# A first block of 128 tokens, another order of the DMA queue, and eight matmuls on zeros in an attention layer with feed-forward

### Which function is being tuned?

```
q = (x @ wq.T + bq).reshape(b, h, t, d)      # k and v in the same way
q, k = rope(q), rope(k)                      # (re*c - im*s, re*s + im*c)
scores = einsum('bhqd,bhkd->bhqk', q, k) / sqrt(d)
p = softmax(scores)
o = einsum('bhqk,bhkd->bhqd', p, v).transpose(0, 2, 1, 3).reshape(b, t, m)
x = layernorm(x + o @ wo.T + bo)
x = layernorm(x + relu(x @ W1[1] + b1[1]) @ W2[1] + b2[1])
```

### What was edited?

The first 64 tokens of each half of sequence 0 (128 in all) are loaded, transposed, projected, split on VectorE and taken through a small DRAM tensor ahead of everything else, and the slot of group 0 is filled from them. The other groups of sequence 0 are read in two pieces (64 tokens of each half, then 128). On the sync engine's queue each `rows_to_slot(g)` comes ahead of the transfers of later sequences, which are spread over the groups. Part writes go in one DMA for each part (terms reordered to make that possible). The rotation factor is made on VectorE from rows broadcast to all partitions, without a matmul; the bias of v is added by GpSimd instead of by a matmul. Late projections on TensorE are cut in halves and spread over steps 0 to 13, and those of v for sequences 2 and 3 come at steps 21 and 29. Eight bf16 matmuls of 128 x 512 on zeros stand at the head of TensorE's program. The feed-forward weights and biases are loaded later.

```diff
+FIRST = 64
 SC = 8 * NG
+WARM = 8
...
+        first_dram = nc.dram_tensor("first_dram", (2, 128, TERMS, 2 * FIRST), BF16, kind="Internal").ap()
...
+            for u in range(2):
+                sp.dma_start(x_first[FIRST * u:FIRST * u + FIRST], x[0, HALF * u:HALF * u + FIRST]).then_inc(ld_first, 16)
             for i, t in enumerate((rot_cos, rot_sin)):
                 row = min(T, t.shape[0] - 1)
-                sp.dma_start(rot[:, i], t[row:row + 1]).then_inc(ld_small, 16)
+                sp.dma_start(rot[:, i], t[row].partition_broadcast(128)).then_inc(ld_rot, 16)
+            load_x(0)
             for i, t in enumerate((bq, bk)):
                 sp.dma_start(bqk[:, i:i + 1], t.rearrange("(p o) -> p o", o=1)).then_inc(ld_small, 16)
-            sp.dma_start(bv_row[:], bv.rearrange("(o p) -> o p", o=1)).then_inc(ld_bv, 16)
-            load_x(1)
-            sp.dma_start(w_nat[:, 3], wo).then_inc(ld_wo, 16)
-            load_x(2)
-            load_x(3)
-            for i, w in enumerate((bo, b2[E_SEL])):
-                sp.dma_start(bias_bc[:, i], w.partition_broadcast(128)).then_inc(ld_bias, 16)
-
-            def parts_out(tensor, parts, dram, b, part, out):
-                for t0, n in (Q_RUNS if tensor == "q" else K_RUNS)[part]:
-                    sp.dma_start(dram[b, :, t0:t0 + n],
-                                 parts[:, b, part - 1].unsqueeze(1).to_broadcast([128, n, T])).then_inc(out[b], 16)
-
-            def write_q(b):
-                sp.wait_ge(qf_ok, 2 * b + 2)
-                parts_out("q", q_parts, q_dram, b, 1, q_out)
-                sp.wait_ge(q_split, 3 * b + 2)
-                parts_out("q", q_parts, q_dram, b, 2, q_out)
-                sp.wait_ge(q_split, 3 * b + 3)
-                parts_out("q", q_parts, q_dram, b, 3, q_out)
-
-            def write_k(b):
-                sp.wait_ge(kf_ok, 2 * b + 2)
-                parts_out("k", k_parts, k_dram, b, 1, k_out)
-                sp.wait_ge(k_split, 3 * b + 2)
-                parts_out("k", k_parts, k_dram, b, 2, k_out)
-                sp.wait_ge(k_split, 3 * b + 3)
-                parts_out("k", k_parts, k_dram, b, 3, k_out)
+            for b in range(1, B):
+                load_x(b)
...
+            def part_out(dram, parts, terms, i, out):
+                sp.dma_start(dram[:, terms[i]], parts.unsqueeze(1).to_broadcast([128, N_TERMS[i], parts.shape[-1]]))\
+                  .then_inc(out, 16)
+
+            def write_first():
+                for i in range(3):
+                    for qk, terms in enumerate((Q_TERMS, K_TERMS)):
+                        sp.wait_ge(first_split, (1, 3, 4)[i])
+                        part_out(first_dram[qk], parts_first[:, i, qk], terms, i, first_out)
+
+            def read_first():
+                sp.wait_ge(first_out, 96)
+                sp.wait_ge(all_fill, 2)
+                for qk, whole in enumerate((q_all, k_all)):
+                    for u in range(2):
+                        sp.dma_start(whole[U1 * u:U1 * u + KS, 0, :, 0:FIRST],
+                                     first_dram[qk].rearrange("(c d) t n -> (d t) c n", d=DK)[:, :, FIRST * u:FIRST * u + FIRST])\
+                          .then_inc(qk_first, 16)
+
+            def write_qk(b):
+                for i in range(3):
+                    if i:
+                        sp.wait_ge(q_split, 3 * b + i + 1)
+                    else:
+                        sp.wait_ge(q_part, b + 1)
+                    part_out(q_dram[b], q_parts[:, b, i], Q_TERMS, i, q_out[b])
+                    if i:
+                        sp.wait_ge(k_split, 3 * b + i + 1)
+                    else:
+                        sp.wait_ge(k_part, b + 1)
+                    part_out(k_dram[b], k_parts[:, b, i], K_TERMS, i, k_out[b])
...
-            write_q(0)
-            write_k(0)
-            sp.wait_ge(all_fill, 2)
-            read_back(0, 0, 64, qk_first)
-            read_back(0, 64, HALF, qk_in[0])
+            write_first()
+            read_first()
+            write_qk(0)
+            read_back(0, FIRST, 2 * FIRST, qk_second)
+            read_back(0, 2 * FIRST, HALF, qk_in[0])
             write_v(0)
             read_v(0)
-            sp.dma_start(w1_sb[:], w1[E_SEL]).then_inc(ld_ffn, 16)
-            sp.dma_start(w2_sb[:], w2[E_SEL].rearrange("(m p) n -> p m n", p=128)).then_inc(ld_ffn, 16)
-            for m in range(2):
-                sp.dma_start(b1_sb[:, m:m + 1], b1[E_SEL, 128 * m:128 * m + 128].rearrange("(p o) -> p o", o=1)).then_inc(ld_ffn, 16)
-            write_k(1)
-            write_q(1)
-            sp.wait_ge(all_fill_1, 2)
-            read_back(1, 0, HALF, qk_in[1])
-            write_v(1)
-            read_v(1)
             for g in range(NG):
                 rows_to_slot(g)
-                if g in (0, 1):
-                    write_k(g + 2)
-                    write_q(g + 2)
-                    write_v(g + 2)
-                    read_v(g + 2)
-                if g == 2:
-
-                    sp.wait_ge(slot_0, 1)
+                if g == 0:
+                    write_qk(1)
+                    for i, w in enumerate((bo, b2[E_SEL])):
+                        sp.dma_start(bias_bc[:, i], w.partition_broadcast(128)).then_inc(ld_bias, 16)
+                elif g == 1:
+                    sp.wait_ge(all_fill_1, 2)
+                    read_back(1, 0, HALF, qk_in[1])
+                    write_v(1)
+                elif g == 2:
+                    read_v(1)
+                    write_qk(2)
+                    sp.dma_start(w1_sb[:], w1[E_SEL]).then_inc(ld_ffn, 16)
+                    sp.dma_start(w2_sb[:], w2[E_SEL].rearrange("(m p) n -> p m n", p=128)).then_inc(ld_ffn, 16)
+                    for m in range(2):
+                        sp.dma_start(b1_sb[:, m:m + 1], b1[E_SEL, 128 * m:128 * m + 128].rearrange("(p o) -> p o", o=1))\
+                          .then_inc(ld_ffn, 16)
+                elif g == 3:
+
+                    sp.wait_ge(q_slot_0, 1)
                     sp.wait_ge(slots_first, 3)
                     read_back(2, 0, HALF, qk_in[2])
-                if g == 6:
+                    write_v(2)
+                elif g == 4:
+                    read_v(2)
+                    write_qk(3)
+                elif g == 5:
+                    write_v(3)
+                elif g == 6:
                     sp.wait_ge(qk_refilled, G)
                     read_back(3, 0, HALF, qk_in[3])
+                elif g == 7:
+                    read_v(3)
                 if g >= 10 and (g - 10) % 4 == 0:
...
+            pool.memset(q_all[:, 0].rearrange("p c n -> p (c n)").bitcast(F32), 0.0).then_inc(all_fill, 1)
...
+            def add_bv(b):
+                pool.wait_ge(v_copied, b + 1)
+                pool.tensor_tensor(v_nat[:, b], v_nat[:, b],
+                                   bv_perm[:].unsqueeze(1).to_broadcast([128, TILES, D]), ALU.add).then_inc(v_nat_ok, 1)
...
+            pool.wait_ge(bv_ok, 1)
             split_qk(1)
-            pool.wait_ge(v_in[0], 64)
+            add_bv(0)
+            add_bv(1)
+            pool.memset(k_all[:, 1].rearrange("p c n -> p (c n)").bitcast(F32), ONES).then_inc(all_fill_1, 1)
+            pool.memset(q_all[:, 1].rearrange("p c n -> p (c n)").bitcast(F32), 0.0).then_inc(all_fill_1, 1)
+            pool.wait_ge(consts_ok, 2)
             pool.wait_ge(v_zero, 1 + G)
-            for q in range(G):
-                ins = copy_v(q, 0)
-            ins.then_inc(v_zero, 1)
-            pool.wait_ge(consts_ok, 2)
             for g in range(NG):
                 split_max(g)
-                if g in (0, 2):
-                    split_qk(2 + g // 2)
-                if g == 1:
-                    pool.wait_ge(ld_bias, 16 * N_BIAS)
-                    for b in range(B):
-                        pool.wait_ge(xT_ps_ok, b + 1)
-                        pool.tensor_tensor(x_nat[:, b], x_nat[:, b], bias_bc[:, 0].unsqueeze(1).to_broadcast([128, TILES, D]),
-                                           ALU.add).then_inc(x_bo_ok, 1)
+                if g == 0:
+                    split_qk(2)
+                    first_v(0)
+                    first_v(1)
+                elif g == 1:
+                    first_v(2)
+                    first_v(3)
+                    split_qk(3)
+                elif g in (2, 3):
+                    add_bv(g)
+                if 3 <= g < 3 + B:
+                    add_bo(g - 3)
                 if 2 <= g < NG - 2:
...
+            act.wait_ge(xT_first_ps_ok, 1)
+            act.copy(xT_first[:], s_ps[:, 0, 0:2 * FIRST]).then_inc(xT_first_ok, 1)
             copy_x(0)
-            copy_w()
-            evacuate(0)
-            evacuate(1)
+
+            act.wait_ge(wvT_ps_ok, 1)
+            act.copy(wT[:, 2].rearrange("p (c t d) -> p c t d", c=4, t=4),
+                     o_ps[:, 0:128].rearrange("p (t c d) -> p c t d", c=4, t=4)).then_inc(wvT_ok, 1)
```

(271 more changed lines are left out.)

97 lines of the change are left out of this document (39 added, 58 removed).

### What does the profiler show before the change?

How to read it: one execution, slowest core, us unless ns; L and a number is a source line. 1 busy time by engine, 2 the same in 40 slices (tenths; PEclk the granted TensorE clock), 3 DMA queues, 4 the chain that set the end, 5 groups by cost and what they waited for, 6 DMA issues and landing times.

```text
span 291.5 us, 4004 instructions
## 1 busy us (share of the span) xinstructions
PE 217.8 (75%) x1278; PEld 69.4 (24%) x1278; DVE 192.3 (66%) x393; ACT 172.7 (59%) x321; POOL 99.9 (34%) x194
## 2 busy tenths in 40 slices
PE   3947984039852998888798987979898887986490
PEld 2522330001110121223121332312142231323350
DVE  7416686027971699998988889899879982103304
ACT  3540790026851588877786766778668778673130
POOL 8052174500591031430653408075241307000511
PEclk9995895555996599999999999999999998899756
DMA  5499569755254900005900000100000010000101
GB/s 167 135 210 121 119 206 155 113 167 149 93 165 86 162 12 6 4 1 87 136 4 6 0 7 0 40 5 2 5 3 5 2 40 4 0 0 3 36 0 36
DMA packets 43403, 18.15 MB, mean 62 GB/s; under 512 B 20629, under 2 KB 43286, under 8 KB 43382
## 3 DMA queue, kind: packets, MB, share of 16 engines
q1 hardware_dynamic: 42950, 17.70, 31.3%
q10 hardware_dynamic: 432, 0.20, 0.2%
HBM read 9.24 MB, written 8.65 MB: 61 GB/s over the span
## 4 chain that ended last, share of the span: by engine, by line
PE 37%; DVE 32%; DMA 12%; ACT 6%; issue 5%; SPq 4%; POOL 3%; POOLq 0%; DVEq 0%; ACTq 0%
DVE neg_max L596 24%; PE o_ps L772 14%; PE s_ps L752 8%; DMA k_all<-k_dram 4%; DMA v_dram<-v_nat 4%; PE st_ps L760 3%; ACT probs L506 3%; PE mi_ps L812 2%; PE mi_ps L818 2%; SPq L258 2%; DVE stats L635 1%; PE st_ps L905 1%; SPq L230 1%; DMA q_dram<-q_parts 1%; DMA x_nat<-in_L_attn_x 1%
## 5 line engine op out<-in xcount | busy, mean ns | idle before, releaser
L596 DVE TENSOR_REDUCE neg_max<-s_ps 128x1 f32<-128x512 f32 x256 | 160.7, 679 | 47.5 <-PE s_ps L752 46.9
L506 ACT ACTIVATE probs<-st_ps 128x512 f32<-128x512 f32 x256 | 136.2, 604 | 74.5 <-PE st_ps L760 73.9
L752 PE MATMUL s_ps<-k_slot,q_slot 48*128 48x512 bf16 x256 | 86.7, 416 | 49.0 <-DVE neg_max L596 17.5
L760 PE MATMUL st_ps<-q_slot,k_slot 51*128 51x512 bf16 x256 | 84.4, 405 | 2.7 <-ACT probs L506 2.7
L772 PE MATMUL o_ps<-probs,v_slot 128*32 128x512 f32 x512 | 71.9, 635 | 3.4 <-ACT y_raw L512 2.6
L752 PEld LDWEIGHTS s_ps<-k_slot,q_slot 48*128 48x128 bf16 x256 | 19.7, 96 | 139.2 <-DVE neg_max L596 92.4
L374 POOL CAST m_src<-neg_max 128x16 bf16<-128x16 f32 x16 | 3.2, 198 | 103.9 <-DVE neg_max L596 103.9
L760 PEld LDWEIGHTS st_ps<-q_slot,k_slot 51*128 51x128 bf16 x256 | 19.7, 95 | 13.5 <-ACT probs L506 10.1
L395 POOL TENSOR_SCALAR var_eps<-mv 128x4 f32<-128x4 f32 x8 | 1.8, 228 | 45.4 <-DVE mv L640 45.4
L772 PEld LDWEIGHTS o_ps<-probs,v_slot 128*32 128x32 f32 x512 | 10.5, 110 | 21.1 <-issue 15.1
L365 POOL COPY v_slot<-v_all 128x64 f32<-128x64 f32 x32 | 6.5, 238 | 20.0 <-issue 11.4
(11 more groups left out here) (120 smaller groups left out, 205.4 us busy)
## 6 DMA issues: line engine op xcount, KB each, us to landing
q_all<-q_dram SPq DMA_DIRECT2D x6, 384.0 KB, 6.1
k_all<-k_dram SPq DMA_DIRECT2D x6, 384.0 KB, 10.0
q_dram<-q_parts SPq DMA_DIRECT2D x4, 384.0 KB, 3.0
q_dram<-q_parts SPq DMA_DIRECT2D x12, 128.0 KB, 2.8
k_dram<-k_parts SPq DMA_DIRECT2D x4, 384.0 KB, 2.7
x_nat<-in_L_attn_x SPq DMA_DIRECT2D x4, 256.0 KB, 3.5
k_dram<-k_parts SPq DMA_DIRECT2D x4, 256.0 KB, 2.9
v_dram<-v_nat SPq DMA_DIRECT2D x4, 256.0 KB, 6.1
```

The source lines that it names most:

```text
L506: act.activation(probs[:, kt, 2 * p + u], st_ps[:, n % 3], ACT.Exp).then_inc(exp_done, 1)
L596: dve.tensor_reduce(neg_max[:, g % G, u, i:i + 1], s_ps[:, n % 3], AX.X, ALU.max, negate=True)\
L752: pe.matmul(s_ps[:, n % 3], q_slot[U1 * u:U1 * u + KS, q, p, 128 * qt:128 * qt + 128], k_slot[U1 * u:U1 * u + KS, q, p], start=True, stop= ...
L760: pe.matmul(st_ps[:, n % 3], k_slot[U1 * u:U1 * u + KP, q, p, 128 * kt:128 * kt + 128], q_slot[U1 * u:U1 * u + KP, q, p], start=True, stop ...
```

### How fast was the old version?

| | before |
|---|---|
| median of 3 runs (lowest, highest) | 292.25 us (289.25, 294.72) |
| the profiled execution, its span | 293.28 us, 291.5 us |
| PE busy | 217.8 us (75%) |
| DVE busy | 192.3 us (66%) |
| ACT busy | 172.7 us (59%) |
| POOL busy | 99.9 us (34%) |
| chain that ended last | PE 37%, DVE 32%, DMA 12%, ACT 6%, issue 5%, SPq 4%, POOL 3% |
| DMA moved | 18.15 MB, mean 62 GB/s |

### Did it help?

The kernel now needs 3.9% less time.

| | before | after |
|---|---|---|
| median (lowest, highest) | 291.69 us (289.25, 294.72), 4 runs | 279.85 us (277.37, 281.46), 4 runs |
| ratio after to before, 95% interval | | 0.9613 (0.9504 to 0.9723) |
| profiled execution: span | 291.5 us | 277.6 us |
| PE, DVE, ACT, POOL busy | 217.8, 192.3, 172.7, 99.9 us | 219.6, 193.9, 172.4, 106.8 us |
| DMA moved | 18.15 MB | 18.68 MB |

The kernel is 11.8 us faster by the medians, 13.9 us by the two profiled spans. Busy times hardly moved; idle time went away.

A forecast was written before the change was run, and what follows sets the result against it. The prediction took the sync engine's queue to bound the start, holding rows that step 16 needs. It summed 292.3 - 14.7 (wait removed) - 4 (earlier scores) + 1 (costs taken back) to about 274 us, range 266 to 284.

The forecast's parts named there:

- The bound: At the start: the sync engine's queue, not an engine, holds back the rows that TensorE's step 16 needs.
- Step 16 near 44 us: First transposed score tile on TensorE: would start near 44 us instead of 63.
- 14.7 us for the wait taken away: Before step 16: pure wait for group 0's rows, 48.1 to 62.8 us, removed by putting rows ahead of sequence 1.
- the 1 us: At the start: taken back for finer reads, more DMA issues, v work in the loop and sequence 0's v transfers.
- From there on the work of a step is the same: Loop behind step 16: work per step unchanged, and the tail too; no gain counted there.
- First scores 4 us earlier: At the start: the 128-token first block brings the first scores from 22.98 to about 19 us.
- Nothing for the zero matmuls at the head: Head of TensorE's program: zero matmuls run while it waits for its first data, given no gain.
- The strongest way to a loss: Queue waits for GpSimd's v bias ahead of rows; sequence 1's read late for step 32: about 290 us, 294 with contention.

### Why was the prediction right, and which of its steps missed?

The main cause of the gain: on the sync engine's queue the rows with the maxima of a group, for which the transposed score tiles wait, now go out ahead of the transfers of later sequences. With this order alone, put into the kernel before, the time was 277.8 us in the median (269.2 to 279.0 in four executions) against 291.9 us, as much as with the whole change (279.9 us); that the rest of the change adds anything is not shown. With all else of the change kept and the transfers of sequence 1 put back in front of the rows, step 16, at which the transposed score tiles begin, went from 53.2 back to 63.3 us; before the change it was at 63.1.

- **The bound was named rightly.** The prediction said that at the start the queue is the bound and not an engine, since the rows with the maxima of group 0 were ready at 40.4 us and went out at 58.4. The chain after has no DMA in front of step 16. The Trainium skill, page "DMA: Bandwidth & Descriptors", section "Anatomy of one DMA — SWDGE (gpsimd) path", says that any wait on a semaphore happens on the issuing sequencer before dispatch. The traces agree: a wait of 10.24 us for one write of v held back rows that had nothing to do with it.
- **Step 16 near 44 us: missed.** It came at 53.2. The prediction took 14.7 us for the wait taken away and 4 us for earlier scores, less 1 us for all that comes in their place; that makes 45.4, as the 44 leaves the 1 us out. The 17.7 us were worth 9.9. The step that failed is the 1 us: two things came in place of the old wait. First, GpSimd split the maxima of group 0 at 42.4 us though they were there at 33.9, since a bias addition on v of sequence 1 and two fills stood in front in its program. VectorE stood 4.6 us for the split, and TensorE behind it. With the additions and fills moved behind the split the time was 274.8 us, 5.0 us less. Second, TensorE ran at half clock from about 20 to 60 us, 1.2 instead of 2.4 GHz, after it stood idle from 16.6 to 20.0 us, and its projections then set the pace of the steps. Sixteen matmuls on zeros in that gap kept the full clock to about 33 us and gave 5.3 us (274.6 us). Both together gave 9.7 us and step 16 at 45.2 us (270.2 us): close to where the prediction had put it for this change.
- **"From there on the work of a step is the same": missed, to the other side.** The loop behind step 16 was 3.4 us shorter. The kernel before had a second wait of 8.1 us at step 32, for the rows of group 2, behind transfers of sequence 3 on the same queue. The prediction reckoned with the first such wait only. After the change there is one of 3.9 us at the rows of group 4, step 48. With only the transfers of sequence 1 put back in front, the time was 283.0 us, still 9.8 us below the kernel before beside it, and its loop took 189.2 us instead of 198.7. With the order alone the loop took 192.9 us.
- **The two misses partly cancelled, and that is luck.** 9.9 us at step 16, 3.4 in the loop and 0.6 in the tail are the 13.9 us between the profiled spans, where 17.7 was forecast. The measured 279.85 us is in the range 266 to 284, 5.9 us above the likeliest value.
- **First scores 4 us earlier: nearly right, but worth nothing here.** They came 2.95 us earlier (20.03 instead of 22.98 us). With the queue order of sequence 1 put back, step 16 did not move from before (63.3 and 63.1 us). With the new order, the maxima of group 0 were ready 8.5 us before GpSimd took them up. The changed kernel freed of the late split and of the early fall of the clock took 270.2 us, no less than the fastest execution of the order alone (269.2 us); that kernel without the first block was not tried.
- **Nothing for the zero matmuls at the head: right.** Without them 280.3 us against 279.9, inside the spread of either.
- **The strongest way to a loss.** It was that GpSimd's bias addition on v holds the queue ahead of the rows, and that the read of sequence 1 comes too late for step 32. A bias addition did hold the rows, not through the queue but through GpSimd's own program order, and that of sequence 1. Step 32 had no such wait; the only long one in the loop was the one of 3.9 us at step 48.

### What carries over to other kernels?

When one wait is long, ask for each engine in its chain what else its program holds in front of the same item: with the DMA queue put in order, the same rows next stood behind a bias addition and two fills on GpSimd that nothing needed yet. Follow the trace beyond the first such wait, since a queue in the wrong order is likely to make another at each later stage, and an experiment that undoes only one stage sees only its share. An idle gap of TensorE costs twice where it is followed by work that TensorE bounds: the gap, and the slower steps behind it.

### What did the runs show of the hardware?

- The clock can stay at half through busy time. With the queue order alone, TensorE was busy 9.6 to 9.8 us of each 10 from 30 to 60 us at a granted clock of 0.50; in the kernel before, which has the same TensorE program, it was back at 0.95 in the stretch from 30 to 40 us. The kernel with the queue order alone took 269.2 us in an execution with a mean clock of 0.918 and 277 to 279 us in the three with 0.884 to 0.904. The Trainium skill, page "TensorE: Matmul & The Clock Gate", Part 1, says that "the default state is throttled, and activity releases the throttle". These stretches of 0.50 at full occupation do not agree with its second half; the fall after the gap from 16.6 to 20.0 us agrees with the first. What made the clock return in one execution and not in the other stays open.
- The column of the granted clock can mislead at the very start. It shows 1.00 for the first 20 us of the kernel before and of the one without zeros, but the first pair of projection matmuls there took 2.07 and 2.08 us, and a later pair of the same shape 1.02 and 1.12 us. Durations of one shape are the safer reading there. By them the start runs at half clock. The eight zeros at the head took 3.60 us, 0.45 us each, and the sixteen later ones 3.62 us, 0.23 us each. Behind the eight, four transposes took 0.60 us instead of 1.06, and the projection after them was back at 1.86 us.
